# Second-table rows copied out by ScalarE, scale and add on VectorE, and fewer rank products in a graph kernel

**Profile.** One profiled execution on the slowest core, in us unless ns is written; L12 is line 12 of the kernel. 1 busy time (PEld: TensorE's weight loads), 2 busy tenths in 40 slices (PEclk: granted clock), 3 DMA queues, 4 the chain that ended last, 5 costly groups with the idle time before them and its releaser, 6 DMA issues. The chain is left out here.

```text
span 4115.3 us, 107058 instructions
## 1 busy us (share of the span) xinstructions
PE 3052.5 (74%) x34321; PEld 2867.8 (70%) x34321; DVE 2531.2 (62%) x7095; ACT 2178.0 (53%) x5496; POOL 2144.8 (52%) x2288
## 2 busy tenths in 40 slices
PE   6557877777777777777777777777777777777874
PEld 5446777677777777777777767767777777776773
DVE  3666566666666665666666666656666666666545
ACT  4545555555555555555555555555555555555556
POOL 4545555555555555555555555555555555555540
PEclk8658888888888888888888888888888888888885
DMA  8666666666666666666666666666666666666644
GB/s 257 188 180 187 177 172 185 181 177 176 168 172 168 173 169 173 175 179 186 172 177 171 172 174 174 168 169 179 181 174 181 186 172 175 177 173 172 180 128 125
DMA packets 941475, 722.41 MB, mean 176 GB/s; under 512 B 205674, under 2 KB 902248, under 8 KB 940961
## 3 DMA queue, kind: packets, MB, share of 16 engines
q1 hardware_dynamic: 867898, 563.59, 49.5%
q0 software_dynamic: 71680, 146.94, 13.1%
q10 hardware_dynamic: 1383, 4.95, 0.3%
HBM read 676.15 MB, written 39.00 MB: 174 GB/s over the span
## 5 line engine op out<-in xcount | busy, mean ns | idle before, releaser
L825 POOL DMA_INDIRECT rows<-A_tab,src_now x2240 | 2127.2, 950 | 1793.2 <-DMA src_now<-col_src 742.1
L1669 PE MATMUL bank<-spare,arrays 128*128 128x128 bf16 x9900 | 765.3, 245 | 710.5 <-ACT spare L989 695.9
L1669 PEld LDWEIGHTS bank<-spare,arrays 128*128 128x128 bf16 x9900 | 693.1, 111 | 763.8 <-issue 628.2
L1602 PE MATMUL bank<-arrays 128*128 128x64 f32 x4480 | 663.8, 311 | 1.5 <-issue 1.0
L1602 PEld LDWEIGHTS bank<-arrays 128*128 128x128 f32 x4480 | 635.7, 226 | 15.9 <-issue 13.4
L957 ACT ACTIVATE arrays<-arrays 128x1024 f32<-128x1024 f32 x280 | 295.8, 1056 | 637.9 <-DVE arrays L1160 624.1
L980 ACT ACTIVATE arrays<-arrays 128x512 bf16<-128x512 bf16 (+1 forms) x429 | 263.0, 613 | 664.6 <-issue 638.0
L1160 DVE SCALAR_TENSOR_TENSOR arrays<-rows,meta_now,bank 128x128 f32<-128x128 f32 x2240 | 601.1, 342 | 3.7 <-PE bank L1592 3.7
L1345 DVE TENSOR_TENSOR spare<-spare,bank 128x512 f32<-128x512 f32 (+1 forms) x429 | 286.2, 667 | 444.7 <-ACT spare L989 440.2
L1692 PE MATMUL bank<-spare 128*128 128x128 f32 x3300 | 537.5, 315 | 0.0
L1692 PEld LDWEIGHTS bank<-spare 128*128 128x128 f32 x3300 | 480.8, 224 | 0.0
(11 more groups left out here) (156 smaller groups left out, 3410.7 us busy)
## 6 DMA issues: line engine op xcount, KB each, us to landing
spare<-A_tab SPq DMA_DIRECT2D x396, 768.0 KB
arrays<-slot_tab SPq DMA_DIRECT2D x396, 256.0 KB
rows<-A_tab,src_now POOLq DMA_INDIRECT x2240
at_row<-at_tab SPq DMA_DIRECT2D x560, 64.0 KB
b_part<-B_tab SPq DMA_DIRECT2D x560, 48.0 KB
spare<-A_tab SPq DMA_DIRECT2D x66, 192.0 KB
B_tab<-arrays SPq DMA_DIRECT2D x24, 384.0 KB, 2.8
A_tab<-spare SPq DMA_DIRECT2D x24, 384.0 KB, 2.7
```

The costliest lines, as they stand in the source:

```text
L825: nc.gpsimd.indirect_dma_start(out=rows[:, slot, t, :], out_offset=None, in_=A_tab, in_offset=bass.IndirectOffsetOnAxis(ap=src_now[:, slot ...
L1602: last = nc.tensor.matmul(win_ps[:, 0:WINDOW], hid[:, slot % 2, t, :], onehot[:, slot, t, :], start=(t == 0), stop=(t == TILES - 1))
L1669: last = nc.tensor.matmul(a_ps[:, j, :], a_spread[:, q % 2, c, j * P:(j + 1) * P], a_pack[:, q % 3, 2 * j + c, part, :], start=(c == 0 and ...
```

**Starting point.**

| what | value |
|---|---|
| time, median of 3 (lowest, highest) | 4118.64 us (4118.38, 4128.63) |
| profiled execution: its own time, its span | 4117.14 us, 4115.3 us |
| mean granted TensorE clock | 0.826 |
| busy: TensorE, VectorE, ScalarE, GpSimd | 74%, 62%, 53%, 52% |
| busy share of the DMA engines, mean rate | 0.6 to 0.7 in most slices, 176 GB/s |

**Task.**

```python
x_i = x[src] * edge_weight[:, None]
x_j = x[dst]
h = relu(concatenate([x_i, x_j], 1) @ W1 + b1)      # W1: 256 x 128
out = zeros_like(x).at[dst].add(h @ W2 + b2)
return layernorm(x + out)
```

**Patch.** Three things change together. (1) ScalarE no longer multiplies A by the slots' weights in four instructions of 128 columns; it copies all of B's rows out of PSUM in one instruction of up to 512 columns. VectorE no longer adds B in one instruction of 512 columns; it computes `a_ps * weight + copy` in four instructions of 128. (2) The order within a step changes: TensorE gathers B first and A last, ScalarE rectifies first and spreads last, VectorE adds first and spreads last. A gather of A now waits for VectorE's result of the pack before (`slot_z`), a gather of B for ScalarE's copy (`b_copied`). (3) The one-hot digits of a whole list stay in SBUF (one place for each of 30 tiles, in place of a ring of two slices; `SPARE` grows from 10240 to 11264 words), and the product with `ones` adds the tiles of the slice before and of this one by windows that run across the two: 5 products a slice in place of 8.

```diff
@@ ScalarE @@
-            def weigh(k, q):
+            def copy_b(k, q):
-                act.wait_ge(a_gathered, k * PACKS - PACKS + q + 1)
-                act.wait_ge(slots_read, k)
+                act.wait_ge(b_gathered, k * PACKS - PACKS + q + 1)
                 hold(act, list_scattered, k * PACKS - PACKS + q - 2 if q >= 3 else k * PACKS - PACKS)
-                for j in range(pack_kinds(q)):
-                    last = nc.scalar.activation(slot_hid[:, q % 3, j, :], a_ps[:, j, :], ACT.Copy,
-                                                scale=slot_w[:, 4 * q + j:4 * q + j + 1])
-                last.then_inc(weighed, 1)
+                n = pack_kinds(q)
+                nc.scalar.copy(slot_hid[:, q % 3, 0:n, :], b_ps[:, 0:n, :]).then_inc(b_copied, 1)
@@ ScalarE, body @@
                         for j in pack_steps(i):
+                            if 0 <= j - 1 < PACKS:
+                                hidden_slots(k, j - 1)
+                            if 0 <= j + 1 < PACKS:
+                                copy_b(k, j + 1)
                             if j + 2 < PACKS:
                                 spread_slots(k, j + 2)
-                            if 0 <= j < PACKS:
-                                weigh(k, j)
-                            if 0 <= j - 1 < PACKS:
-                                hidden_slots(k, j - 1)
@@ VectorE @@
             def add_slots(k, q):
...
-                dve.wait_ge(weighed, k * PACKS - PACKS + q + 1)
-                dve.wait_ge(b_gathered, k * PACKS - PACKS + q + 1)
-                nc.vector.tensor_tensor(slot_hid[:, q % 3, 0:n, :], slot_hid[:, q % 3, 0:n, :], b_ps[:, 0:n, :],
-                                        ALU.add).then_inc(slot_z, 1)
+                dve.wait_ge(a_gathered, k * PACKS - PACKS + q + 1)
+                dve.wait_ge(b_copied, k * PACKS - PACKS + q + 1)
+                for j in range(pack_kinds(q)):
+                    here = slot_hid[:, q % 3, j, :]
+                    last = nc.vector.scalar_tensor_tensor(out=here, in0=a_ps[:, j, :], scalar=slot_w[:, 4 * q + j:4 * q + j + 1],
+                                                          in1=here, op0=ALU.mult, op1=ALU.add)
+                last.then_inc(slot_z, 1)
@@ VectorE, body @@
                         for j in pack_steps(i):
+                            if 0 <= j < PACKS:
+                                add_slots(k, j)
+                                hot_slots(k, j)
                             if j + 2 < PACKS:
                                 spread_kinds(k, j + 2)
-                            if 0 <= j < PACKS:
-                                hot_slots(k, j)
-                                add_slots(k, j)
@@ TensorE @@
             def ranks_before(k, i):
...
+                n, at = slice_tiles(i), i * SLICE
+                def add(weights, to, of, first=False):
+                    return nc.tensor.matmul(before_ps[:, to:n, :], weights[:, :], digits[:, of:of + n - to, :], start=first,
                                             stop=False, skip_group_check=True)
...
                 if i > 0:
-                    shifted((i - 1) % 2, slice_tiles(i - 1), after, False, False)
+                    add(after, 0, at - SLICE)
                 pe.wait_ge(digits_ready, k * SLICES + i + 1)
-                shifted(i % 2, slice_tiles(i), upto, i == 0, True).then_inc(before_ready, 1)
+                last = add(upto, 0, at, first=i == 0)
+                for d in range(1, n if i == 0 else SLICE):
+                    last = add(ones_bf, 0, at - SLICE + d) if i > 0 else add(ones_bf, d, 0)
+                last.then_inc(before_ready, 1)
...
             def gather_a(k, q):
...
-                hold(pe, weighed, k * PACKS - PACKS + q)
+                hold(pe, slot_z, k * PACKS - PACKS + q)
...
             def gather_b(k, q):
...
-                hold(pe, slot_z, k * PACKS - PACKS + q)
+                hold(pe, b_copied, k * PACKS - PACKS + q)
...
             def pack_step(k, j):
                 if 0 <= j + 1 < PACKS:
-                    gather_a(k, j + 1)
+                    gather_b(k, j + 1)
                 if 0 <= j - 1 < PACKS:
                     scatter_slots(k, j - 1)
                 if 0 <= j + 1 < PACKS:
-                    gather_b(k, j + 1)
+                    gather_a(k, j + 1)
```

More of the change, by code:

```diff
@@ L29 @@
 PREP_STEPS = 20
-SPARE = 10240
+SPARE = 11264
 def steps(eng, count, ring, body, ahead=0, first=0):
@@ L236, in gnn_kernel @@
         slot_hid = in_list_room(3 * 512).rearrange("p (r j d) -> p r j d", r=3, j=4)
-        digits = in_list_room(2 * SLICE * KINDS // 2).bitcast(BF16).rearrange("p (r t g) -> p r t g", r=2, t=SLICE)
+        digits = in_list_room(LIST_TILES * KINDS // 2).bitcast(BF16).rearrange("p (t g) -> p t g", g=KINDS)
         place_hot = in_list_room(2 * SLICE * P // 2).bitcast(BF16).rearrange("p (r t e) -> p r t e", r=2, t=SLICE)
@@ L371, in gnn_kernel @@
         b_gathered = sem("b_gathered")
-        weighed = sem("weighed")
+        b_copied = sem("b_copied")
         slot_z = sem("slot_z")
@@ L1287, in find_digits @@
                 n = slice_tiles(i)
-                hold(dve, before_ready, k * SLICES + i - 1)
-                hold(dve, loaded, k * SLICES + i - 1)
-                nc.vector.tensor_tensor(digits[:, i % 2, 0:n, :], kind_ps.unsqueeze(1).broadcast_to((P, n, KINDS)),
+                nc.vector.tensor_tensor(digits[:, i * SLICE:i * SLICE + n, :], kind_ps.unsqueeze(1).broadcast_to((P, n, KINDS)),
                                         l_kind[:, i * SLICE:i * SLICE + n].unsqueeze(2).broadcast_to((P, n, KINDS)),
@@ L1298, in find_places @@
                 hold(dve, placing, (k * SLICES + i) * 2)
-                nc.vector.tensor_tensor(ranks[:, 0:n, :], digits[:, i % 2, 0:n, :], before_ps[:, 0:n, :],
+                nc.vector.tensor_tensor(ranks[:, 0:n, :], digits[:, i * SLICE:i * SLICE + n, :], before_ps[:, 0:n, :],
                                         ALU.mult).then_inc(ranked, 1)
@@ L1302, in find_places @@
                 nc.vector.tensor_tensor(load[:, i % 2, 0:n, :, :],
-                                        digits[:, i % 2, 0:n, :].unsqueeze(3).broadcast_to((P, n, KINDS, WORDS)),
+                                        digits[:, i * SLICE:i * SLICE + n, :].unsqueeze(3).broadcast_to((P, n, KINDS, WORDS)),
                                         word_ps[:, i * SLICE:i * SLICE + n, :].unsqueeze(2)
@@ L1317, in read_slots @@
                 hold(dve, list_scattered, k * PACKS - PACKS)
-                hold(dve, weighed, k * PACKS - PACKS)
                 nc.vector.tensor_copy(slot_meta[:, :, :], load_ps[:, :, 0:2].rearrange("p g w -> p w g"))
@@ L1340, in add_slots @@
             def add_slots(k, q):
-                n = pack_kinds(q)
-                dve.wait_ge(weighed, k * PACKS - PACKS + q + 1)
-                dve.wait_ge(b_gathered, k * PACKS - PACKS + q + 1)
-                nc.vector.tensor_tensor(slot_hid[:, q % 3, 0:n, :], slot_hid[:, q % 3, 0:n, :], b_ps[:, 0:n, :],
-                                        ALU.add).then_inc(slot_z, 1)
+                dve.wait_ge(a_gathered, k * PACKS - PACKS + q + 1)
[5 more added lines that the diff above has]
+                last.then_inc(slot_z, 1)
             def body(k, counts, consumes, finishes):
@@ L1614, in ranks_before @@
             def ranks_before(k, i):
-                def shifted(slot, n, weights, first, up, last_of=None):
-                    last = nc.tensor.matmul(before_ps[:, 0:n, :], weights[:, :], digits[:, slot, 0:n, :], start=first,
+                n, at = slice_tiles(i), i * SLICE
+                def add(weights, to, of, first=False):
+                    return nc.tensor.matmul(before_ps[:, to:n, :], weights[:, :], digits[:, of:of + n - to, :], start=first,
                                             stop=False, skip_group_check=True)
[L1621 to L1625, removed]
                 hold(pe, ranked, k * SLICES + i)
                 if i > 0:
-                    shifted((i - 1) % 2, slice_tiles(i - 1), after, False, False)
+                    add(after, 0, at - SLICE)
                 pe.wait_ge(digits_ready, k * SLICES + i + 1)
-                shifted(i % 2, slice_tiles(i), upto, i == 0, True).then_inc(before_ready, 1)
+                last = add(upto, 0, at, first=i == 0)
+                for d in range(1, n if i == 0 else SLICE):
+                    last = add(ones_bf, 0, at - SLICE + d) if i > 0 else add(ones_bf, d, 0)
+                last.then_inc(before_ready, 1)
             def place_loads(k, i):
@@ L1652, in turn_slots @@
                 pe.wait_ge(slots_read, k)
-                hold(pe, weighed, k * PACKS - PACKS)
+                hold(pe, slot_z, k * PACKS - PACKS)
                 pe.sem_inc(go, 1)
@@ L1699, in finish_list @@
                 pe.wait_ge(list_diag_ready, k - 1)
-                hold(pe, slot_z, k * PACKS - PACKS)
+                hold(pe, b_copied, k * PACKS - PACKS)
```

**Estimate beforehand.** TensorE, paced by the A gather's wait behind ScalarE's weighing, bounds a 112 us turn; about 11 us less waiting and 6 from a faster clock make about 95, 540 us over 32 turns: 3,590 us, 8 in 10 between 3,440 and 3,800.

**Effect.** The kernel now needs 12.4% less time.

| what | before | after |
|---|---|---|
| time, median (lowest, highest) | 4123.64 us (4118.38, 4132.52) | 3612.40 us (3611.40, 3620.53) |
| profiled execution: span | 4115.3 us | 3609.6 us |
| mean granted TensorE clock | 0.826 | 0.850 |
| busy: TensorE, VectorE, ScalarE, GpSimd | 74%, 62%, 53%, 52% | 81%, 74%, 55%, 60% |

The ratio of the times is 0.8763, 95% interval 0.874 to 0.8785: the change makes the kernel faster by 12.4%.

A forecast was written before the change was run, and what follows sets the result against it.

The forecast's parts named there:

- The ring as the bound: Main loop: A gather waits for weighing, weighing for spreading, spreading for the same pack's B gather; 21 us a turn.
- Half of the wait stays: First A gather of a block: still waits behind VectorE's place finding and fused add; saving about 11 us a turn.
- The clock: TensorE's products after gather waits: shorter pauses give a faster clock, saving 6 us more a turn.
- The sum: Main loop turn: 112 us becomes about 95, 17 us in 32 turns, 540 us in all.
- VectorE's extra work: VectorE in the main loop: 13 x 0.68 = 9 us of added work a turn, most of it in idle time.
- The price of the four fused instructions: VectorE's scaling and adding of a pack: 4 x 0.342 = 1.37 us in place of 0.69.
- B gathered first: TensorE's order in a step: B goes before A, as part of cutting the wait behind ScalarE's spreading; no separate size.
- The rank products: TensorE's products with `ones`, 5 a slice in place of 8: a saving under 1 us a turn.
- GpSimd's floor of 81 us a turn: GpSimd's work for the indirect gathers: 64 x (0.945 + 0.32) = 81 us a turn, a floor not reached.
- The strongest way to a slower end: A gather's wait keeps its length, VectorE releases it and adds 0.7 us in 7 blocks: about 4,280 us; slower, chance 0.07.

**Why the prediction was right, and where it was not.**

The change makes the kernel faster, 3612.4 us from 4123.6 us, because of the order in which ScalarE works within a step. Before, it spread pack j+2 (made the one-hot columns with which TensorE gathers B rows) ahead of weighing pack j (multiplying the gathered A rows by the edges' weights); the spreading had to wait for the B gather of pack j, and the next A gather waited for the weighing. In the kernel before, moving the spreading behind the weighing and the rectifying, and nothing else, gave 3621.2 us, ratio 0.8768 against the 0.8763 of the whole change, and the spreading's wait, 352.5 us in 2,000 us before, was gone. The whole new order with the old arithmetic gave 3410.5 us, ratio 0.8264. The new arithmetic with the old order gave 4647.4 us, slower by 518 us. So the order brought more than the whole gain, and the arithmetic took about 190 us of it back.

- **The ring as the bound: right.** The prediction read from the waits that the A gather's wait for ScalarE's weighing, 21 us a turn of the loop, was a ring through the spreading and the B gather. The runs bear this out from both sides: taking the spreading out of the ring gave the gain (3621.2 us), and adding a link to it (the fused add, in the old order, 4647.4 us) took the A gather's wait to 360.3 us in 1,500 us, 31 a turn of 129 us.
- **"Half of the wait stays": right in sum by luck, wrong in place.** The prediction left the A gather half of its wait, because VectorE's place finding and fused add still stand ahead of it; the half was read from no row, and it gave a saving of 11 us a turn. That gather's wait fell further, from 21 to 3.7 us a turn, and 5.4 us a turn of new waiting arose where the scatter stands behind ScalarE's rectifying. All of TensorE's waits in the two stretches together went from 476 us in 17.8 turns to 237 us in 15.3, from 26.7 to 15.5 us a turn, which is 11.2 us. So two misses cancel: the gather saved 17 us a turn and other waits grew by 6.
- **The clock: smaller than predicted.** Six us a turn were put down to it. TensorE's busy time fell from 3052.5 to 2914.1 us, 138 us or 4.2 us a turn of the 33, the rank products' saving included. In the kernel before, the 24 products of an A gather took 2.72 us after a pause of 3.44 us, at a granted clock of 0.50, the lower of the two levels (1.2 and 2.4 GHz); after a pause of 0.18 us they took 1.50 us, at 1.00, the higher. The granted clock of the span rose only from 0.826 to 0.850, and to 0.887 with the order alone. The Trainium skill (TensorE: Matmul & The Clock Gate, section "What's actually happening") says that the clock is throttled by default and that activity releases it; this trace agrees, with those two durations and clocks.
- **The sum: near.** A turn was predicted to go from 112 to 95 us and went to 97.8 in the stretch read; the 511 us gained are 15.5 us for each of 33 turns, where 17 us in 32 turns, 540 us, were said. The terms in it are the two above, one right by luck and one too large.
- **VectorE's extra work, "most of it in idle time": half right, and the cost of the arithmetic was left out.** The prediction let most of 9 us a turn of added VectorE work vanish and, beyond the half of the wait that it left at the A gather, took nothing off the gain for the arithmetic. With the arithmetic undone in the new order the kernel took 3423.2 us, so the arithmetic costs the change 189 us, 5.7 us a turn. With VectorE's add lengthened by an addition of 548 ns in that kernel it took 3476.6 us: VectorE was busy 182 us longer and the time grew by 53 us. TensorE's idle time grew by 88 us there, and its products took 39 us less at a higher granted clock (0.891 against 0.872 in the profiled executions). Against the same kernel the change has 131 us more of idle time and 53 us more of products. So VectorE's length accounts for about two thirds of the idle time; what makes the rest, and why the clock differs, stays open. In the traces the scatter's wait for the rectifying, which stands behind VectorE's fused add, is 5.4 us a turn with the change and 2.6 with the arithmetic undone, and the A gather's 3.7 and 0.2.
- **The price of the four fused instructions: too high.** 4 x 0.342 = 1.37 us were taken; the timeline has the four within 1.12 us, since their profiled times overlap. So VectorE was busy 5.4 us a turn longer in the change than with the arithmetic undone (2656.2 against 2478.8 us), and not 9. The Trainium skill (VectorE: DVE Perf Modes, section "The TRN2 errata — SBUF-src ops pay a fixed extra latency per instruction") says that an instruction which reads SBUF pays a fixed cost, a wide one once and several narrow ones each. The trace agrees, for instructions that read one operand from SBUF and one from PSUM: the addition of B takes 688 ns for 512 columns and 421 ns for 256, not half of 688, and a fused instruction of 128 takes 344 ns.
- **B gathered first: not needed for the gain.** The prediction named it as part of the cure. With A gathered first, as before, and the old arithmetic, the new order was faster by 202 us than the change. Whether the new arithmetic, in which ScalarE reads B, needs B first was not run by itself.
- **The rank products: right.** Under 1 us a turn was said; alone they gave a ratio of 0.9957, about 18 us in 33 turns, and on top of the new order nothing (3423.2 against 3410.5 us).
- **GpSimd's floor of 81 us a turn: right.** It is not reached: 97.8 us with the change, 90.1 us with the order alone (1,420 gathers in 2,000 us, 64 a turn).
- **The strongest way to a slower end** was that the wait keeps its length and passes to VectorE, at 4,280 us. That is what the new arithmetic does in the old order, and it is worse than was said, 4647.4 us: the longer ring is paid at both A gathers of a block, with waits of 4.26 and 0.72 us in its timeline, from 3.44 and 0.18.

**What to carry to other kernels.**

When one engine's largest wait names an instruction on another in-order engine, look at what stands ahead of that instruction there and what it waits for in turn; an operation that prepares a later round, put ahead of the one that frees the buffer, closes a ring. Here, moving it behind cost nothing, and two lines gave 12.3%. Test the order and the arithmetic of such a change apart: here the arithmetic alone cost 12.6%, and the order without it gained 17.4%. An engine with a quarter of its time idle is not free if a gather waits for it within each round: here an addition of 548 ns a pack on such an engine cost 53 us.

**What was unexpected of the hardware.**

- The profiled times of short instructions of one engine overlap. The fused instructions of 128 columns on VectorE take 344 ns each, but four of them in a row take 1.12 us; so do four weighings of 360 ns on ScalarE. A sum of mean durations is too high for them by 23% and 29%.
- Fewer products are not always less time. On top of the new order the 5 rank products in place of 8 made the kernel no faster (3423.2 against 3410.5 us). The granted clock of the span was 0.872 to 0.880 in its four executions, against 0.878 to 0.887 with 8 products. Why is not shown.

GpSimd's instructions that issue the indirect gathers did not get longer as the transfers grew denser. In the stretch from 1000 to 3000 us, the lines of busy time for the order alone (the last three numbers are the granted clock, the DMA engines' busy share and GB/s):

```profile
1000.00:3000.00 2000.00, 1727.52 (x22086) 1614.93 (x22085) 1519.76 (x4338) 1331.16 (x3391) 1343.93 (x1420) 0.93 0.79 216
```

And for the kernel before:

```profile
1000.00:3000.00 2000.00, 1521.63 (x17704) 1442.11 (x17706) 1250.32 (x3482) 1059.09 (x2716) 1070.24 (x1133) 0.85 0.64 174
```

At DMA shares of 0.64 and 0.79 such an instruction took 945 and 947 ns. How long the transfers themselves took was not read.
